# Two copied weight blocks and a first matrix product moved inside a planned order, and the last eight scatters spread over three semaphores

## The diff under test

Three edits. First, `w_in` of blocks 22 and 23 is taken from the loop into the planner's chain of weight copies, with the waits on `n_bi(1)` (the second stretch's table of experts) and on `h_mm` two blocks back; so it stands wherever the planner finds room, and no longer behind `x_out(22)` and `x_out(23)`. Second, `h_mm(22)` goes from the loop into the planner's chain, behind `x_out(22)`. Third, the eight sends of the last batch, which all counted on one semaphore, now count on three in turn, and each waits until the one three before it has landed, in the planner's model and in the program; block 22's load waits for the last of each of the three.

```diff
         for i in range(2):
             for k in range(4):
-                yield do("f_send", 1, b, i, k, slot=b % 4, by=16, aside=(b > 3), after=[("f_gb", b), ("clear", 2 * b + 1)])
+                sent = 4 * i + k
+                three_back = [("f_send", 1, b, (sent - 3) // 4, (sent - 3) % 4)] * (b == NB - 1 and sent >= 3)
+                yield do("f_send", 1, b, i, k, slot=4 + sent % 3 if b == NB - 1 else b % 4, by=16, aside=(b > 3), after=[("f_gb", b), ("clear", 2 * b + 1)] + three_back)
...
     def weights_in():
-        for n in range(FIRST):
-            yield do("w_in", n, aside=True, after=[("w12", 2), ("n_bi", 0)] + [("h_mm", n - 2)] * (n >= 2))
+        for n in range(FIRST + 2):
+            yield do("w_in", n, aside=True, after=[("w12", 2), ("n_bi", int(n >= FIRST))] + [("h_mm", n - 2)] * (n >= 2))
...
     def rest_turned(n):
         yield do("x_t", n, bank=n % 2, first=True, after=[("xb", n), ("x_out", FIRST - 1)] + [("x_out", n - 1)])
-        yield do("x_out", n, bank=n % 2, last=True, after=[("h_mm", FIRST - 2 + n - FIRST)])
+        yield do("x_out", n, bank=n % 2, last=True, after=[("h_mm", n - 2)])
+        if n == FIRST:
+            yield do("h_mm", n, bank=2 + n % 3, first=True, after=[("w_in", n), ("h_mm", n - 1)])
...
             if n > lo:
                 p.add("x_t", n + 1, bank=bk, first=True)
-            p.add("w_in", n + 1)
-            if n > lo:
+                p.add("w_in", n + 1)
                 p.add("x_out", n + 1, bank=bk, last=True)
         if lo <= n < hi:
             bk = 2 + n % 3
-            p.add("h_mm", n, bank=bk, first=True)
+            if n > lo:
+                p.add("h_mm", n, bank=bk, first=True)
...
         def all_sent():
-            return [done("f_send", 1, b, 1, 3) for b in range(4, NB)]
+            return [done("f_send", 1, b, 1, 3) for b in range(4, NB - 1)] + [done("f_send", 1, NB - 1, 1, k) for k in (1, 2, 3)]
...
                 on.wait_ge(*done("clear", 2 * b + 1))
+                if b == NB - 1 and 4 * i + k >= 3:
+                    on.wait_ge(*done("f_send", l, b, (4 * i + k - 3) // 4, (k + 1) % 4))
                 pool.indirect_dma_start(xsD[:, :], bass.IndirectOffsetOnAxis(pu[:, i, k:k + 1], 0), route(1)["src"][:, i, 0:ROW], None).then_inc(mine("f_send", l, b, i, k), 16)
```

## What the kernel has to compute

```
logits = t @ gate_w.T + gate_b
vals, idx = top_k(logits, 4);  G = scatter of softmax(vals)
h = einsum('mh,eoh->emo', t, w1) + b1
a = min(h[..., ::2], 7);  b = clip(h[..., 1::2], -7, 7)
act = a * sigmoid(1.702 * a) * (b + 1)
y = einsum('emi,edi->emd', act, w2) + b2
x = x + gb * einsum('me,emd->md', G, y)
```

## Baseline

| what | value |
|---|---|
| median of three runs | 1027.69 us (1025.85 to 1029.56) |
| the profiled execution's own time | 1029.68 us |
| its span | 1027.4 us |
| granted TensorE clock, mean | 0.981 of full |
| TensorE matmul busy | 963.9 us, 94% |
| VectorE busy | 725.1 us, 71% |
| ScalarE busy | 673.7 us, 66% |
| GpSimd busy | 427.4 us, 42% |

### Its profile

How to read it: one execution, slowest core, us unless ns; L and a number is a source line. 1 busy time by engine, 2 the same in 40 slices (tenths; PEclk the granted TensorE clock), 3 DMA queues, 4 the chain that set the end, 5 groups by cost and what they waited for, 6 DMA issues and landing times.

```text
span 1027.4 us, 20506 instructions
## 1 busy us (share of the span) xinstructions
PE 963.9 (94%) x6020; PEld 818.0 (80%) x6020; DVE 725.1 (71%) x2545; ACT 673.7 (66%) x1944; POOL 427.4 (42%) x450
## 2 busy tenths in 40 slices
PE   7999999999999999999999999997889979999980
PEld 4769878888987887887888788886668879999980
DVE  2555656777776777778679677875888868888870
ACT  2656767668668757858776876783745547777750
POOL 2322431332371362156137215414255655656673
PEclk9999999999999999999999999998999999999995
DMA  9925993895699620021012004226357899999954
GB/s 307 305 90 198 376 377 119 305 377 186 231 365 376 231 84 2 5 73 61 1 53 85 1 2 167 74 114 262 83 164 170 225 245 215 227 223 221 222 125 82
DMA packets 93725, 180.53 MB, mean 176 GB/s; under 512 B 9949, under 2 KB 29085, under 8 KB 92717
## 3 DMA queue, kind: packets, MB, share of 16 engines
q1 hardware_dynamic: 73467, 148.55, 43.6%
q0 software_dynamic: 18800, 30.30, 13.3%
q10 hardware_dynamic: 1346, 0.36, 0.2%
HBM read 77.71 MB, written 107.99 MB: 181 GB/s over the span
## 4 chain that ended last, share of the span: by engine, by line
PE 82%; DVE 7%; issue 3%; DMA 2%; POOL 2%; ACT 1%; ACTq 1%; DVEq 0%; SPq 0%; POOLq 0%
PE bank L1099 12%; PE bank L1063 10%; PE bank L1035 10%; PE bank L1108 5%; PE bank L1053 5%; PE bank L1025 5%; PE bank L1014 4%; PE bank L985 3%; PE bank L900 3%; PE bank L891 3%; PE bank L1054 3%; PE bank L1044 2%; PE bank L1024 2%; PE bank L969 2%; PE bank L1007 2%
## 5 line engine op out<-in xcount | busy, mean ns | idle before, releaser
L1894 POOL TENSOR_TENSOR RB<-RB 128x512 f32<-128x512 f32 x64 | 66.8, 1043 | 276.4 <-DVE RB L1673 276.2
L1099 PE MATMUL bank<-RB 128*128 128x128 f32 x1264 | 156.5, 277 | 4.3 <-ACT RB L1364 2.3
L1099 PEld LDWEIGHTS bank<-RB 128*128 128x128 f32 x1264 | 149.4, 193 | 7.2 <-ACT RB L1364 3.3
L1063 PE MATMUL bank<-RA,RB 128*128 128x256 f32 x512 | 132.4, 381 | 0.0
L1364 ACT ACTIVATE RB<-RA,nw 128x512 f32 x158 | 105.3, 715 | 41.0 <-PE bank L1099 16.4
L1035 PE MATMUL bank<-RA 128*128 128x256 f32 x512 | 121.3, 380 | 0.0
L1035 PEld LDWEIGHTS bank<-RA 128*128 128x128 f32 x512 | 94.7, 190 | 15.0 <-issue 3.3
L1063 PEld LDWEIGHTS bank<-RA,RB 128*128 128x128 f32 x512 | 91.3, 190 | 13.0 <-issue 2.3
L1870 POOL TENSOR_TENSOR qs<-qs,half 128x4 f32<-128x4 f32 x64 | 65.6, 1025 | 63.6 <-DVE qs L1682 55.9
L1108 PE MATMUL bank<-RB,BC 128*128 128x256 f32 x316 | 82.0, 383 | 2.9 <-DVE BC L1800 2.8
L1265 ACT ACTIVATE RB<-bank 128x256 f32<-128x256 f32 x128 | 48.8, 381 | 43.9 <-PE bank L1054 43.3
(11 more groups left out here) (251 smaller groups left out, 2408.4 us busy)
## 6 DMA issues: line engine op xcount, KB each, us to landing
xsD<-BC SPq DMA_DIRECT2D x17, 4232.0 KB, 32.8
RB<-in_w2b SPq DMA_DIRECT2D x79, 256.0 KB, 3.8
RB<-xsD SPq DMA_DIRECT2D x61, 264.5 KB, 3.9
BC<-modD SPq DMA_DIRECT2D x16, 512.0 KB, 4.3
X<-xsD SPq DMA_DIRECT2D x18, 264.5 KB, 3.3
RA<-in_w SPq DMA_DIRECT2D x2, 2048.0 KB, 7.2
RA<-in_w SPq DMA_DIRECT2D x6, 512.0 KB, 8.6
RA<-in_L_attn_Wq SPq DMA_DIRECT2D x1, 2048.0 KB, 13.6
```

Source lines behind the costliest of these rows:

```text
L1063: m = pe.matmul(bank[5][:, t * 256:t * 256 + 256], OT[:, u % 2, t * 128:t * 128 + 128], Wo[:, h, :], start=(h == 0 and t == 0), stop=(h == ...
L1099: m = pe.matmul(ps[:, 128 * j:128 * j + 128], WS[:, n % 2, c, 128 * j:128 * j + 128], XT[:, n % 2, c * 128:c * 128 + 128], start=(c == 0), ...
L1894: pool.tensor_tensor(sq, qrow, qrow, ALU.mult).then_inc(mine("q_sq", p), 1)
```

## Timing with the edit

Change in run time: +0.19%.

The changed kernel takes 1030.80 us (median of 35 runs, 1027.24 to 1035.13), and the kernel before, timed beside it as often, 1028.96 us (1025.85 to 1032.5). The ratio is 1.0019, with a 95% interval of 1.001 to 1.0028: slower by about 1.9 us, beyond noise but within 0.3%. The forecast was 1.7 us faster, 1026.0 us, counted from 1027.69 us, the median of the first three runs; with 35 runs the kernel before stands 1.3 us higher, so 1.3 us of the 4.8 us between 1026.0 and 1030.80 us is the base and not the change.

A forecast was written before the change was run, and what follows sets the result against it. A chain of transfers ends the passage between the stretches, with TensorE busy almost without a gap behind it. Earlier product -1.6 to -3.8 us plus sends -0.5 to +3.5, likeliest about -1.7: 1026.0 us, range 1022.4 to 1029.2.

The forecast's parts named there:

- The gain from starting block 22's first product sooner: Passage to the second stretch: with earlier weight copies block 22's product begins at 830.4 us instead of 834.21, 1.6 to 3.8 us sooner.
- The cost of the later sends: Last batch's sends: the new wait itself mostly costs nothing, but additions slipping in make it -0.5 to +3.5 us.
- holes of 0.6 us: In the planner's model, before the fourth and the seventh send: room for output additions of 1.6 + 0.3 us each.
- The last send is put off by 1.9 to 3.8 us: Last batch's sends: one or two output additions that stood behind all sends slip in and delay the last by that much.
- Part comes back as the last send lands faster: With less behind it, the last send may land in 3.1 us and not in 5.45, giving back 2.3 us.
- Its slower way: Both additions slip in, last send still takes 5.45 us, block 23's turning first: +2.2 us; with colliding later loads some 1031 us.
- block 23's turning first: If the planner orders it so, block 22's product begins only at about 832.6 us, 1.6 us sooner instead of 3.8.
- TensorE is busy almost without a gap behind it, so what is gained reaches the end: Behind the passage: what block 22's first product gains or loses should reach the kernel's end nearly whole.

## Afterwards

### Why the forecast was wrong

The forecast was a gain of 1.7 us; the loss was 1.9 us (ratio 1.0019, 1.001 to 1.0028). Two terms of its sum were mis-sized. The gain from starting block 22's first product sooner was put at 1.6 to 3.8 us and measured 0.2 and 1.1 us in two sets. The cost of the later sends was put at -0.5 to +3.5 us and taken at some +1.0 us in the likeliest sum (-2.7 + 1.0 = -1.7 us); with the third edit alone it measured 3.3 us (ratio 1.0032).

**The main cause: the planner's new order around the last eight sends.** The wait for the send three back made the planner find two holes of 0.6 us, into which it put two additions to the output of 1.6 + 0.3 us, and it put two more ahead of the residual's last steps. With this order and neither the new semaphores nor the waits in the program the kernel took 1030.53 us against 1027.54 us, ratio 1.0024: the whole loss. With the old order and only the early weight copies and planned product it took 1027.0 us against 1028.45 us in one set and 1027.38 us against 1027.54 us in another (0.9989 and 0.9998). The waits and semaphores are not wholly cleared: added to the old order they made the kernel 1.6 us slower (0.6 to 2.6 us, both sets together), added to the new order not at all. Why they don't add up stays open.

**How the order costs it.** Counted from the first of the last eight sends in each trace, in the four traces with the new order and the seven with the old one (one execution each):

| | old order | new order |
|---|---|---|
| last send | 9.0 to 9.3 us | 12.8 to 13.1 us |
| block 22's load goes out | 14.4 to 15.5 us, mean 15.1 | 17.5 to 18.0 us, mean 17.7 |
| block 22's result on VectorE, copies early | 32.0 to 34.8 us, mean 33.6 (5 traces) | 35.3 to 38.1 us, mean 36.7 (3 traces) |
| the same, copies late | 35.5 and 36.7 us | 37.8 us |
| TensorE at the half clock, 815 to 845 us, copies early | 0 to 3.4 us, mean 2.0 | 3.4 to 10.2 us, mean 6.8 |
| from block 22's result to block 70's | 138.0 to 138.3 us | 137.8 to 138.1 us |

The loads come 2.6 us later, the result 3.0 us, and from block 22 to block 70 every kernel runs at the same pace within 0.5 us, so a delay in the passage stays that far. Three things make up the 3.0 us, and no run separates them. One is the later load. Another is TensorE's list: the second product of block 21 moved ahead of block 22's turning. Before, it stood behind the turnings, where its activation had time; in the changed kernel TensorE stood idle for 3.78 us in front of it, up to 829.87 us. That activation is slow in itself, since the first edit's copy for block 23 (1.33 us) precedes its tanh on ScalarE, and the residual's last steps, which the additions pushed from 822.6 us to 826.5 us, run beside it on GpSimd: two VectorE instructions of normally 0.42 us took 0.90 and 1.32 us. As the load of block 22 landed only at about 829.9 us, the moved product itself cost little here, some 0.9 us (from 829.87 us to the turning at 830.84 us). The third is the clock: the longer idle stretches were followed by 4.8 us more at the half level, which costs up to half of that, 2.4 us, by an estimate from the table and from the first product of a block, which took 1.95 us at the full level and up to 3.78 us at the half one. Where the traces spent the same 3.4 us at it, the changed kernel (35.3 us) was only 0.5 to 0.8 us behind the old order (34.5 to 34.8 us).

The traces explain the order against the early copies alone; they don't show where the changed kernel loses its 1.9 us against the kernel before. In these two profiles its result of block 22 stands 0.6 us ahead (844.41 us and 844.98 us) and that of block 70 0.8 us; only behind block 70 it falls back, to a span that is 1.2 us longer. That last part takes 46.3 us in the changed kernel and 44.3 us in the kernel before, but it takes 43.9 to 46.5 us in the other kernels with full loads too, in either order.

**The clock's part.** The granted clock in 4 us windows of the changed kernel (columns: window, busy time of PE, PEld, DVE, ACT, POOL, granted clock, share of DMA, GB/s):

```profile
826.00:830.00 4.00, 0.22 (x2) 0.13 (x2) 3.11 (x5) 1.53 (x3) 3.83 (x5) 1.00 0.77 149
830.00:834.00 4.00, 3.53 (x17) 3.14 (x18) 0.48 (x1) 0.38 (x1) 3.19 (x4) 0.64 0.93 225
834.00:838.00 4.00, 3.74 (x29) 3.48 (x29) 1.97 (x7) 2.30 (x5) 1.87 (x3) 0.93 1.03 294
```

and of the kernel with the early copies alone:

```profile
826.00:830.00 4.00, 2.74 (x19) 2.07 (x18) 2.93 (x8) 1.91 (x4) 3.52 (x5) 1.00 0.87 234
830.00:834.00 4.00, 4.00 (x34) 3.64 (x33) 1.24 (x4) 0.50 (x2) 0.86 (x3) 1.00 1.07 286
834.00:838.00 4.00, 3.19 (x25) 2.84 (x24) 3.07 (x10) 3.74 (x8) 2.42 (x2) 1.00 0.99 269
```

After TensorE was nearly idle from 826 to 830 us the clock stood at the half level (1.2 GHz) for part of the next 4 us, and block 22's product took 3.38 us; with idle stretches of 1.51 us and less it stayed at the full one (2.4 GHz), and the product took 2.05 us. The same early copies in the same old order show what this is worth: block 22's result came 32.0 and 32.1 us behind the first send in the two traces without a stretch at the half clock, and 34.5 to 34.8 us in the three with one. The Trainium skill, page "TensorE: Matmul & The Clock Gate", section "What's actually happening", says that the clock has only these two levels and that activity releases it; this trace agrees, 0.50 and 1.00 in windows of 2 us, with values between only where the level changes. The kernel before has its own dip, a bit earlier (product of block 21, 3.55 us). So the dip isn't new, but the changed kernel seems to spend more time in it: the mean granted clock of the runs is 0.9805 in the changed kernel (37 runs) and 0.9818 in the kernel before (87 runs). In a kernel's own runs time and clock go together (correlation -0.65 to -0.93), 0.87 us for each 0.001; 1.3 x 0.87 = 1.1 us of the loss of 1.9 us goes with the clock. For the order alone against the early copies alone, timed in one set (0.9805 and 0.9823), it is some 1.6 us of 3.2 us. This is a correlation, not a run that held the clock.

**The forecast point by point.**

- "The last send is put off by 1.9 to 3.8 us": right. Both additions slipped in, 3.7 us by the clock of the traces and 4.05 us counted from the first send.
- "Part comes back as the last send lands faster": right in kind. It landed in 3.5 us instead of 5.45 us, and of about 4 us the load of block 22 lost 2.6 us.
- "The product can begin 1.6 to 3.8 us sooner": it began 2.5 us sooner, yet the early copies and planned product alone gave 0.2 and 1.1 us by the ratios of two sets. This term was mis-sized: I read the gain off the start of one product, but the product behind it waits for the same activation chain, and the clock decides how long it takes.
- The cost of the later sends was mis-sized as well, at the weighting: the two additions were taken as a possible misfortune in the range, although the forecast itself had found the holes of 0.6 us. With both taken as given, its own terms (-2.7 us in the middle, +3.8 us, and the 2.3 us of a faster landing or not) give between -1.2 and +1.1 us, no gain to forecast.
- The sum doesn't follow from its terms either. Its slower way, both additions in, no faster landing and block 23's turning first, gives +2.2 us or 1029.9 us, above the range that it states (up to 1029.2 us). That this is near the measured +1.9 us is luck: the last send did land faster, and block 23's turning did not stand first.
- Not seen at all: that a later list on GpSimd also moves TensorE's list, so that a product which filled a wait comes to stand in front of it.
- "TensorE is busy almost without a gap behind it, so what is gained reaches the end": right as far as block 70, see above. It is not the only thing there: loading a quarter of the second weights from block 26 on took 2.4 us off the kernel before (ratio 0.9977), and additions to the output no longer lagged in its trace, but left the distance between the changed kernel and the one before at 1.0021.

### What to carry to other kernels

A wait that is told to a list planner is also a hole that it will fill. Compare the two instruction lists engine by engine around the change before pricing it, and ask of each moved piece what it now stands in front of. A gain read from the start of one instruction on one trace is worth little here: the early copies alone measured 0.9989 in one set of twelve runs and 0.9998 in the next, so an effect of 0.1% needs more runs than that. Look at the granted clock of each.

### What was not expected of the hardware

- The additions are a chain of their own. Two are in flight, and under the loads of the second stretch each took 4.0 to 6.1 us to land (880 to 985 us, median 5.2) against 2.7 us behind the last load, so they fell behind their results from 1.3 us at block 22 to 6.9 us at block 70. With a quarter of the second weights loaded (DMA share 0.80 and 158 GB/s instead of 0.92 and 221 GB/s, from 900 to 950 us) the lag stayed at 1.3 us.
- Idle stretches of TensorE of 2.0 to 2.5 us were already followed by the half clock in five traces, for 3 to 4 us; one of 1.51 us was not. In four traces (the kernel before and the changed kernel, each with a quarter of the second weights, and the kernels with the third edit alone and with the order alone) the half clock lasted 6 to 7 us, behind idle stretches of 2.5 to 3.9 us, while the 3.78 us of the changed kernel were followed by 3.4 us of it. So the idle stretch alone doesn't tell how long it lasts.
- VectorE's instruction that started at 828.50 us, 0.25 us behind a GpSimd one of 1.27 us, ended at 829.82 us, just behind it (829.52 us), and took 1.32 us instead of 0.42 us. The Trainium skill, page "SBUF — State Buffer", section "SBUF: two separate sides", says that the two engines' shared port pair is an exclusive lock held for the whole instruction, which also concerns a VectorE instruction with two inputs in SBUF beside a GpSimd one that reads SBUF, as here; the trace agrees with that. In the kernel before, a VectorE instruction of the same kind that started at 822.39 us, ahead of the GpSimd one of 822.63 us, took 2.20 us and likewise ended 0.29 us behind it, so by these rows its earlier start did not let it go first.
